# Attention outputs divided in transposed form, token gathers of 128 rows, and a new order of the last quarter in the router, in a fused attention and mixture-of-experts kernel

### Which function is being tuned?

```python
x = layernorm(x + attention(x))       # x: 2 x 1024 x 128, f32
x = layernorm(x + experts(x))

# attention: 16 heads of 8
q = x @ Wq + bq;  latent = x @ Wl + bl
k = latent @ Wk + bk;  v = latent @ Wv + bv
attn = softmax(einsum('bihd,bjhd->bhij', q, k) * 8**-0.5)
out = einsum('bhij,bjhd->bihd', attn, v).reshape(B, S, D) @ Wo + bo

# experts: T = 2048 tokens, E = 32 experts, cap = 80, top 2
ri = concat([xf, stats(xf)], -1)      # mean, std, min, max, l2, share of tiny values
h = gelu(ri @ r1_w.T + r1_b);  probs = softmax(h @ r2_w.T)
topp, topi = top_k(probs, 2)
idx = argsort(-where(routed, probs, -inf), axis=0)[:cap].T   # 80 tokens of each expert
xe = xf[idx];  gate, upv = split(xe @ w_up, 2);  ye = (silu(gate) * upv) @ w_down
out = zeros.at[idx].add(w * ye)
# and 16 adjuncts of two experts each: the same gated form, weighted by 0.05 times the summed w
```

### What does the change do?

1. **Division.** DVE transposes each bank in 32 x 32 blocks into `o_rows`, so that a token is a row and the sum of its head one value beside its 8 outputs; it takes the reciprocal of 16 values in each partition instead of 512, multiplies 16 x 8 values into `acc_rows`, and, once all 32 columns of a batch and row half are there, `join_heads` transposes them back into `acc`. The projection then takes one matmul for a tile of 128 tokens instead of two.
2. **Gathers.** The 32 x 80 token numbers are laid out as 20 columns of 128, by 12 small matmuls with a shifted identity and one more copy on DVE, ahead of the first gather. POOL issues 20 gathers of 128 rows instead of 32 of 80, the first 8 ahead of the scatters (before: 12 of 80). PE transposes chunks of 128 rows: of four groups one takes two chunks and three take one.
3. **Order.** On PE the projection of quarter 3 comes ahead of the hidden layer of quarters 0 to 2 (before: behind two of them), and the transposes of quarter 3 ahead of the logits of quarters 0 to 2; two runs of idle matmuls (8 and 10) are left out. On ACT the squares of quarter 3 come ahead of the three GELUs, and the exponentials of the first 12 tiles of logits behind the transposes of quarter 3. On DVE the subtraction of the maxima of those logits, which stood inside the layer norm of quarter 3, comes behind the statistics of that quarter.

```diff
--- before.py
+++ after.py
@@ -38,7 +38,8 @@
 RING = 8
-GATHERED = 12
+CHUNKS = E * CAP // P
+AHEAD = 8
@@ -75,6 +76,12 @@
+def chunks_of(j):
+
+    last = (EPG * CAP * (j + 1) - 1) // P
+    return range(-(-EPG * CAP * j // P) if j % 4 else last - 1, last + 1)
+
@@ -116,7 +123,8 @@
         ring = sb("ring", [P, RING, WROW])
-        acc = sb("acc", [P, B * HGS // 2, S])
+        acc = sb("acc", [P, B, S])
+        acc_rows = sb("acc_rows", [P, 2, QH // 32, B * 32])
@@ -130,6 +138,7 @@
         ubf, onebf, zerobf = (sb(n, [P, P], BF16) for n in ("ubf", "onebf", "zerobf"))
+        shifted = sb("shifted", [CAP, 3 * P], BF16)
         headbf = sb("headbf", [P, QUAD], BF16)
@@ -151,11 +160,11 @@
         assert nc.sbuf_base >= project_end
-        den = sb("den", [P, 2, QH], F32, attention)
-        part = sb("part", [P, 2, QH], F32, attention)
+        o_rows = sb("o_rows", [P, 2, QH], F32, attention)
+        recip = sb("recip", [P, 2, QH // 32], F32, attention)
         attention.close()
         w2 = sb("w2", [P, NT, 2])
-        gidx, sidx = sb("gidx", [CAP, E], U32), sb("sidx", [CAP, E], U32)
+        gidx, sidx = sb("gidx", [P, CHUNKS], U32), sb("sidx", [CAP, E], U32)
@@ -177,10 +186,11 @@
         hote = [sb(f"hote{k}", [P, NT, 3 * E], BF16, router) for k in range(2)]
-        slots, dest, wrap = sb("slots", [CAP, 3 * E], F32, router), sb("dest", [CAP, E], F32, router), sb("wrap", [CAP, E], F32, router)
+        rows = sb("rows", [P, 2 * CHUNKS], F32, router)
+        slots, dest, wrap = sb("slots", [CAP, 3 * E], BF16, router), sb("dest", [CAP, E], F32, router), sb("wrap", [CAP, E], F32, router)
         router.close()
-        xrow = sb("xrow", [CAP, RING * EPG, D])
-        xg = sb("xg", [P, 2, EPG * CAP])
+        xrow = sb("xrow", [P, CHUNKS // 2, D])
+        xg = sb("xg", [P, RING * EPG * CAP])
         sil = sb("sil", [P, 2, EPG + 1, 2 * CAP])
@@ -194,17 +204,17 @@
                  "pre_loaded pre_scores pre_max pre_T pre_split pre_stored pre_step "
-                 "scores_ready exp_done av_done den_step norm_done v_staged "
+                 "scores_ready exp_done av_done den_step norm_done placed heads_joined v_staged "
                  "x_biased y_ps y_ready0 dev_ready sq_ready var_ready rstd_ready ln_done x1_stored split_step power_set "
...
                  "seg_top seg_topT segT_ready seg_all thr_ready thrT_ps ranked prefix_ps hots_ready slots_ps "
-                 "dispatch_ready xT2_ps xT2_ready mean_ready shift_ready last_done dev_summed summed up_ps silu_done act_ready down_ps y_ready scattered "
+                 "slots_ready rows_ps dispatch_ready xT2_ps xT2_ready mean_ready shift_ready last_done dev_summed summed up_ps silu_done act_ready down_ps y_ready scattered "
                  "zero_set zero_stored out_stored "
...
         routed_in = [sem(f"routed_in{q}") for q in range(4)]
-        x_rows = [sem(f"x_rows{g}") for g in range(RING)]
+        x_rows = [sem(f"x_rows{c}") for c in range(CHUNKS // 2)]
         w_in = [sem(f"w_in{g}") for g in range(RING)]
@@ -469,16 +479,14 @@
-                    pe.wait_ge(s["norm_done"], 2 + (2 * b + 1) * 4 + 2 * ih + 2)
+                    pe.wait_ge(s["heads_joined"], q + 1)
                     if q < 2:
...
                     cols = slice(ih * QH + n * P, ih * QH + (n + 1) * P)
-                    for pair in range(2):
-                        mm = pe.matmul(PS[:, Y_BANK, n * P:(n + 1) * P], acc[:, 2 * b + pair, cols], wo_s[:, :],
-                                       start=(pair == 0), stop=(pair == 1))
+                    mm = pe.matmul(PS[:, Y_BANK, n * P:(n + 1) * P], acc[:, b, cols], wo_s[:, :], start=True, stop=True)
                 if tiles.stop == 4:
@@ -527,15 +535,12 @@
                 transpose_statistics(q)
-            for q in range(2):
+            project(3, slice(0, 4))
+            for q in range(3):
                 hidden(q)
-            project(3, slice(0, 4))
-            hidden(2)
+            transpose_tokens(3)
             for q in range(3):
                 logits(q, EARLY_LOGITS)
-            keep_warm(WARM[2], 3)
-            transpose_tokens(3)
-            keep_warm(WARM[3], 3)
             transpose_statistics(3)
@@ -584,18 +589,29 @@
+            pe.wait_ge(s["slots_ready"], 1)
+            wanted = slots[:, 0:2 * E].rearrange("c (f i r) -> c f i r", f=2, r=8)
+            home = PS[:, 3, 0:2 * CHUNKS].rearrange("p (f i k) -> p f i k", f=2, k=5)
+            for r in range(8):
+                k, off = divmod(CAP * r, P)
+                for upper in range(2 if off + CAP > P else 1):
+                    lo = (1 + upper) * P - off
+                    mm = pe.matmul(home[:, :, :, k + upper], shifted[:, lo:lo + P], wanted[:, :, :, r],
+                                   start=(r == 0), stop=(r == 7), skip_group_check=True)
+            mm.then_inc(s["rows_ps"], 1)
             keep_warm(WARM[7], 6)
...
                 def turn(j):
-                    pe.wait_ge(x_rows[j % RING], 16 * EPG * it + 16 * EPG * (j // RING + 1))
+                    chunks = chunks_of(j % RING)
+                    for c in chunks:
+                        pe.wait_ge(x_rows[c], 16 * it + 16 * (j // RING + 1))
...
                     pe.wait_ge(s["y_ready"], it * RING + j + 1)
-                    for e in range(EPG):
-                        mm = pe.transpose(PS[:, 4 * (j % 2), e * CAP:(e + 1) * CAP], xrow[:, j % RING * EPG + e, :],
-                                          ident[0:CAP, 0:CAP])
+                    for i, c in enumerate(chunks):
+                        mm = pe.transpose(PS[:, 4 * (j % 2), i * P:(i + 1) * P], xrow[:, c, :], ident)
                     mm.then_inc(s["xT2_ps"], 1)
@@ -606,12 +622,12 @@
                             mm = pe.matmul(PS[:, 4 * par + 1 + e, c * CAP:(c + 1) * CAP], w[:, o:o + P],
-                                           xg[:, par, e * CAP:(e + 1) * CAP], start=True, stop=True)
+                                           xg[:, (EPG * j + e) * CAP:(EPG * j + e + 1) * CAP], start=True, stop=True)
                     mm.then_inc(s["up_ps"], 1)
...
                         mm = pe.matmul(PS[:, 4 * par + 3, c * 2 * CAP:(c + 1) * 2 * CAP], w[:, o:o + P],
-                                       xg[:, par, :], start=True, stop=True)
+                                       xg[:, EPG * j * CAP:EPG * (j + 1) * CAP], start=True, stop=True)
                     mm.then_inc(s["up_ps"], 1)
@@ -734,16 +750,16 @@
                 transposed(q)
-            for q in range(3):
-                gelu(q)
             last4 = slice(12, 16)
...
             act.activation(sq[:, last4, :], dev[:, last4, :], ACT.Square).then_inc(s["sq_ready"], 1)
-            router_exp(0)
+            for q in range(3):
+                gelu(q)
             act.wait_ge(s["ln_done"], 4)
...
             transposed(3)
+            router_exp(0)
             gelu(3)
@@ -790,7 +806,8 @@
             for ih in range(2):
-                dve.memset(den[:, ih, :], 1.0).then_inc(s["norm_done"], 1)
+                dve.memset(o_rows[:, ih, :], 1.0).then_inc(s["norm_done"], 1)
+                dve.memset(recip[:, ih, :], 1.0).then_inc(s["placed"], 1)
             for u in range(2):
@@ -898,25 +915,23 @@
                 k = 2 * ih + u
-                steps = it * 10 + 5 * ih + 2 * u
                 dve.wait_ge(s["av_done"], it * 4 * BT + (k + 2) * BT)
-                o = PS[:, 6 + u, :]
-                dve.wait_ge(s["norm_done"], it * 4 + k + 1)
+                dve.wait_ge(s["placed"], it * 4 + k + 1)
                 dve.nop(nofuse=True)
-                dve.stream_shuffle(den[:, u, :], o, [0 if u else 31] * 32).then_inc(s["den_step"], 1)
-                dve.wait_ge(s["den_step"], steps + 1)
-                dve.reciprocal(den[:, u, :], den[:, u, :]).then_inc(s["den_step"], 1)
-                dve.wait_ge(s["den_step"], steps + 2)
-                slot = cst[:, bass.ds(it * 2 + u + C_SLOT, 1)]
-                home = acc[:, bass.ds(it, 1), ih * QH:(ih + 1) * QH].rearrange("p a t -> p (a t)")
-                if u == 0:
-                    dve.scalar_tensor_tensor(home, o, slot, den[:, u, :], ALU.mult, ALU.mult).then_inc(s["norm_done"], 1)
-                else:
-                    dve.scalar_tensor_tensor(part[:, ih, :], o, slot, den[:, u, :], ALU.mult, ALU.mult
-                                             ).then_inc(s["den_step"], 1)
-                    dve.wait_ge(s["den_step"], steps + 3)
-                    dve.wait_ge(s["norm_done"], it * 4 + k + 2)
-                    dve.tensor_tensor(home, home, part[:, ih, :], ALU.add).then_inc(s["norm_done"], 1)
+                dve.transpose(o_rows[:, u, :], PS[:, 6 + u, :]).then_inc(s["norm_done"], 1)
+                rows = o_rows[:, u, :].rearrange("p (j c) -> p j c", c=32)
+                dve.wait_ge(s["norm_done"], it * 4 + k + 3)
+                dve.reciprocal(recip[:, u, :], rows[:, :, DH]).then_inc(s["den_step"], 1)
```

(53 more changed lines are left out.)

### What did one profiled run look like?

One profiled execution on the slowest core, in us unless ns is written; L12 is line 12 of the kernel. 1 busy time (PEld: TensorE's weight loads), 2 busy tenths in 40 slices (PEclk: granted clock), 3 DMA queues, 4 the chain that ended last, 5 costly groups with the idle time before them and its releaser, 6 DMA issues.

```text
span 471.9 us, 9991 instructions
## 1 busy us (share of the span) xinstructions
PE 391.1 (83%) x4004; PEld 191.7 (41%) x4004; DVE 218.0 (46%) x440; ACT 303.0 (64%) x320; POOL 106.7 (23%) x101
## 2 busy tenths in 40 slices
PE   8976999989999899999999999992277898699400
PEld 2622333333333233333343433641133898699400
DVE  4780034422443134421479988499884122112063
ACT  4825999999999999999889898350000132212136
POOL 9200030000000000000011101016003767776502
PEclk9867999999999999999999999877599799969855
DMA  4279599630004220032300000000000177500063
GB/s 135 89 187 223 174 351 424 178 86 18 0 0 100 65 39 0 0 81 63 62 24 24 3 24 1 0 22 1 0 1 11 34 266 263 194 24 11 16 178 89
DMA packets 27011, 40.82 MB, mean 86 GB/s; under 512 B 3784, under 2 KB 16528, under 8 KB 26984
## 3 DMA queue, kind: packets, MB, share of 16 engines
q1 hardware_dynamic: 24872, 38.66, 28.1%
q0 software_dynamic: 2048, 1.72, 1.5%
q10 hardware_dynamic: 64, 0.07, 0.1%
HBM read 31.45 MB, written 9.90 MB: 88 GB/s over the span
## 4 chain that ended last, share of the span: by engine, by line
PE 43%; ACT 21%; issue 19%; DVE 7%; DMA 7%; POOL 2%; ACTq 0%; SPq 0%; POOLq 0%; DVEq 0%
ACT probs L705 18%; PE PS L427 13%; PE PS L448 11%; PE PS L608 5%; PE PS L630 3%; DMA xrow<-x_d,gidx 2%; PE PS L480 2%; PE PS L613 2%; POOL routed_d L1271 1%; PE PS L631 1%; PE PS L524 1%; DMA shift_d<-bound 1%; DMA rt<-routed_d 1%; DVE xres L1160 1%; DMA xT_s<-in_xT 1%
## 5 line engine op out<-in xcount | busy, mean ns | idle before, releaser
L705 ACT ACTIVATE probs<-PS 128x1536 f32<-128x1536 f32 (+1 forms) x176 | 236.1, 1416 | 18.8 <-PE PS L427 16.5
L427 PE MATMUL PS<-qst,kst 96*32 96x512 bf16 x2048 | 143.1, 384 | 15.1 <-ACT probs L705 10.1
L448 PE MATMUL PS<-probs,vst 128*32 128x512 f32 x1024 | 133.2, 596 | 0.3 <-ACT probs L705 0.3
L427 PEld LDWEIGHTS PS<-qst,kst 96*32 96x32 bf16 x2048 | 48.0, 96 | 137.9 <-ACT probs L705 84.2
L906 DVE LOAD_MASK_SELECT den<-PS x16 | 0.2, 14 | 129.9 <-PE PS L448 129.9
L763 ACT ACTIVATE sil<-PS 128x320 f32<-128x320 f32 (+1 forms) x32 | 11.8, 371 | 75.4 <-PE PS L608 72.1
L908 DVE RECIPROCAL den<-den 128x512 f32<-128x512 f32 x16 | 53.6, 3353 | 0.6
L448 PEld LDWEIGHTS PS<-probs,vst 128*32 128x32 f32 x1024 | 31.0, 111 | 28.1 <-ACT probs L705 1.6
L1212 POOL COPY vst<-v_s 128x256 f32<-128x256 f32 x8 | 3.2, 399 | 168.4 <-PE PS L448 134.0
L1265 POOL DMA_INDIRECT xrow<-x_d,gidx x32 | 31.0, 970 | 38.5 <-issue 37.9
L352 PE MATMUL PS<-zero 128*128 128x512 bf16 x121 | 36.4, 466 | 1.4 <-DVE zero L789 1.4
(11 more groups left out here) (207 smaller groups left out, 379.3 us busy)
## 6 DMA issues: line engine op xcount, KB each, us to landing
ring<-in_wgroups SPq DMA_DIRECT2D x16, 960.0 KB, 7.7
kst<-kparts_d SPq DMA_DIRECT2D x24, 192.0 KB
qst<-qparts_d SPq DMA_DIRECT2D x24, 192.0 KB
kparts_d<-k_parts SPq DMA_DIRECT2D x10, 256.0 KB, 4.5
routed_d<-zero SPq DMA_DIRECT2D x8, 256.0 KB, 3.4
rt<-routed_d SPq DMA_DIRECT2D x8, 256.0 KB, 5.1
qparts_d<-q_parts SPq DMA_DIRECT2D x6, 256.0 KB, 5.6
xT_s<-in_xT SPq DMA_DIRECT2D x2, 512.0 KB, 4.8
```

Source lines behind the costliest of these rows:

```text
L427: mm = pe.matmul(PS[strip, 3 * (g % 2) + k % GU, :], kst[u][:, hd, c * P + 32 * j:c * P + 32 * j + 32], qst[u][:, hd, ih * QH:(ih + 1) * Q ...
L448: mm = pe.matmul(PS[32 * hd:32 * hd + 32, 6 + u, :], vst[u][:, c, hd, :], probs[:, of % ERING, k % GU, :], start=(c == 0), stop=(c == BT - 1),
L705: act.activation(probs[:, g % ERING, 0:n, :], PS[:, 3 * (g % 2):3 * (g % 2) + n, :], ACT.Exp, scale=SCALE).then_inc(s["exp_done"], 1)
```

### What were the times without the change?

| | |
|---|---|
| time of the kernel, median of 3 runs | 469.32 us (468.31 to 470.46) |
| time of the profiled execution | 473.78 us |
| span of the profiled execution | 471.9 us |
| PE busy | 391.1 us (83%), 4004 matmuls |
| ACT busy | 303.0 us (64%) |
| DVE busy | 218.0 us (46%) |
| POOL busy | 106.7 us (23%) |
| chain that ended last | PE 43%, ACT 21%, issue 19%, DVE 7%, DMA 7%, POOL 2% |

### What was predicted before the run?

The prediction took POOL's indirect DMAs to hold back PE in the experts' groups and the last quarter's chain to bound the router; 3 (router) + 1 (projections) - 1.7 (index layout) + 11 (groups) = 13 us gave 456 us, range 450 to 463.

### What happened to the run time?

Change in run time: -2.7%.

The kernel after takes 457.74 us (median of 6 runs, 455.74 to 465.89) where the kernel before takes 469.74 us (6 runs): 12.0 us less, ratio 0.973 with a 95% interval of 0.969 to 0.977, which is 12.8 us. A second set of executions gave 457.66 us (6 runs) against 469.46, ratio 0.974 (0.969 to 0.978). Some executions lie over 1.5% above the fastest of their kernel (two of the first six of the kernel after, half of the ten in two of the experiments), and the ratios, and the medians that are said to be of the faster runs, leave them out; since the first profile of the kernel after (span 462.4 us) is of such an execution, it is the profile of the second set (span 456.6 us) that is read here. The profiled execution of before was 4 us above its median, so that the spans differ by 15.3 us.

The account below looks back on a forecast made before the run.

Parts of the forecast that it names:

- Issues of POOL bound the experts' groups: Experts' groups: four indirect DMAs of 1.27 us outlast PE's 3.79 us; with 3.25 issues POOL needs 4.1 us; 11 us gained.
- The waits also cost the clock: Experts' groups: PE falls behind its gathers, waits 3.77 us, then runs 9 us at a granted clock of 0.50.
- A gather of 128 rows costs about what one of 80 does: POOL in the experts' groups: each indirect DMA needs 1.27 us, so 3.25 issues a group need 4.1 us instead of 5.1.
- the rival by which POOL's cost goes by rows: Experts' gathers: 128 rows cost POOL 1.55 us instead of 0.97, waits and low clock stay; 472 us, slower given 0.03.
- The index layout costs 1.7 us: Ahead of the first gather: a copy, small matmuls and their waits are added, 1.7 us lost.
- The router gains 3 us in all: Last quarter's chain: shorter division and layer norm 5 us earlier, less later exponentials and squares; net gain 3 us.
- the later exponentials: Router: subtraction of maxima and first exponentials with their table load stand between statistics and routing, some 3.5 us lost.
- Half as many projection matmuls give perhaps 1 us: Last iteration of attention: the halved projections inside it give perhaps 1 us more.
- The sum: Whole kernel: 3 + 1 - 1.7 + 11 = 13 us gained, 456 us.

### Why was the prediction right, and which term was too small?

The prediction was 456 us (450 to 463) for a kernel that took 469.3; measured were 457.7 us against 469.7. The main cause of the gain is that POOL has fewer indirect DMAs to issue for each group of experts: of two kernels that both have the new division and the old order, the one with gathers of 80 rows took 467.1 us and the one with gathers of 128 rows 457.3. Of 15.3 us between the two profiles compared (471.9 and 456.6 us), 10.5 lie in the experts' groups.

- **Issues of POOL bound the experts' groups: right, with one size too large.** Said was that four issues of 1.27 us a group (5.1 us) hold back a PE that needs 3.79, that 3.25 issues would cost 4.1, and that 11 us would come of it with 4 us of stalls left. In the profiles the groups went from 77.2 to 66.7 us, and the waits of PE for rows inside them from 6.5 to 2.1 us. A group costs POOL 3.75 us and not 4.1: 3.25 is the mean over all 52 issues, but the first eight gathers go out ahead of the scatters, and beside them POOL has three issues for a group, which is just PE's pace (3.75 us). With 12 dummy DMAs put back among the gathers of 128 rows (no other part of the change in either kernel) the groups took 81.1 us and the kernel 479.2 instead of 465.2; with 12 arithmetic operations of POOL of about 1.06 us in their place, which move nothing, the kernel took 473.1. POOL's time is thus the cause of about 8 of these 14 us at least; bytes or the DMA queue can have a share only in the other 6.
- **The waits also cost the clock: right for the longest wait, not shown for the rest.** Before, PE ran at a granted clock of 0.54 from 370 to 377 us, behind a wait of 1.60 us, and at 0.50 from 412 to 421, behind one of 3.77 us; those 16 us are worth about 7.7 us by the clock alone (7 x 0.46 + 9 x 0.50), against 1.7 (6 x 0.28) in the kernel after. With the 4.4 us of waits removed that makes 10.4 of the 10.5 us. The Trainium skill, TensorE: Matmul & The Clock Gate, HAM oscillation, describes it so: compute that is short beside its waits for DMA sends PE back to the low clock, and the next tile starts cold. This trace agrees in part, with 0.50 from 412 to 421 us behind a wait of 3.77 us, as long as PE's work on a group (3.79 us). With the 12 dummy DMAs, too, the clock fell behind a wait of 4.72 us (0.62 from 395 to 408 us). But not every wait does it: with the new division alone the clock stayed at 1.00 behind one of 2.36 us. And waits are not needed for it here: in one execution of the kernel after the clock stood at 0.50 from 295 to 313 us while PE was busy for 17.0 of the 18 us, and again from 363 to 376 us, at the first groups, with no wait for rows inside them. So the low clock at the second group before (370 to 377 us, 3.2 of the 7.7 us) need not come from the gathers.
- **A gather of 128 rows costs about what one of 80 does: right**, and with it the rival by which POOL's cost goes by rows (1.55 us) and the kernel takes 472 us fell: 1024 ns against 970.
- **The index layout costs 1.7 us: a little less.** The stretch from the transpose of the tops to the first rows' transposes grew from 26.2 to 27.5 us, by 1.3, and took 27.5 or 27.6 in every kernel with these gathers.
- **The router gains 3 us in all: right in sum, with the shares uncertain.** It went from 33.2 to 30.3 us. The layer norm did start 5 us earlier relative to attention's end, and the later exponentials gave back what was said. The shorter division (2.1 us on DVE instead of 5.6) starts the layer norm only 0.9 us earlier as long as the projection of the last quarter stands behind two hidden layers on PE; moving it ahead of them gives the other 4.0. Of the 2.9 us, 1.8 stay with the old order put back in the whole change (31.4 us, the kernel 458.1 instead of 457.7), which leaves 1.1 us to the order in these profiles and nothing that the times can tell. Even that is within what one program varies by: another profile of the kernel after has 32.7 us there.
- **Half as many projection matmuls give perhaps 1 us: too small.** This term measured 3.4 us. The exponentials of attention took 250.3 us before and 246.9 after, since ACT waited 6.2 us for PE around three projections and now waits 2.8. PE has 24 matmuls of 275 ns less to do there, 6.6 us; a gain of 1 us is as if nearly all of it were hidden behind ACT, but half of it was not. The work that the division takes off DVE (busy 218.0 us before, 161.9 after) shows in no other wait of ACT inside attention: the 3.4 us between those waits account for the whole stretch.
- **The sum: near, and partly by luck.** 3 + 1 - 1.7 + 11 was 13 us, measured were 12.0 by medians, 12.8 by the ratio and 15.3 between profiles. The 11 us were read from a profile of before that was 4 us above its median, and with more low clock in its groups than another execution had: with the transposed division alone, which leaves the groups as they were, they took 73.2 us instead of 77.2, with nearly the same waits (6.4 and 6.5 us) but 3.3 instead of 7.7 us lost to the clock. Against that the gathers save 6.5 us and not 10.5. A base that was too long and a projection term that was 2.4 us too small went against each other.

What stays open: taken alone, the division (467.1 us, 2.6 less) and the gathers (465.2 us, 4.6 less) add up to 7 us, and together they give 12.5 (457.3 us). In their profiles the two kernels with one part alone reached the first exponentials at 42.4 and 41.7 us, where the kernel before and those with both parts took 38.8 to 39.6; 3 us in each would cover it, but whether that comes from the programs or from chance was not tried. The ten executions with the gathers alone lie between 460.5 and 469.8 us. Low-clock stretches at the first groups, like the one of 13 us in the first profile of the kernel after, would explain the slower ones; the longest of the ten executions with the 12 arithmetic operations had one of 12 us there (0.57 from 369 to 381 us), but no profile of a slower execution with the gathers alone was taken.

### What carries over to other kernels?

Where one engine's queue issues small indirect DMAs in step with a matmul loop, count the issues inside the loop for each turn against the turn's length: each costs 1.2 to 1.3 us here almost whatever its rows, so fewer and fuller ones, up to 128 partitions each, shorten it. Count the low clock beside the waits: here it cost 3.3 us in one execution and 7.7 in another, next to the same 6.5 us of waits. And when an engine on the chain runs with few gaps, read its own timeline for the short waits at the places that a change touches, before calling work on another engine hidden.

### What did the hardware show that was not expected?

- Indirect DMA on POOL: 80 rows 970 ns, 128 rows 1024 ns, and 0.30 us between two of them: 60% more rows for 6% more of POOL's time.
- TensorE fell to a granted clock of 0.50 in the router, where it was busy without long gaps: from 295 to 313 us in one execution, in another of the same program only from 299 to 306 and from 310 to 313 us. What decides between them was not found.
- At the first groups of experts the granted clock was at 0.50 for about 3 to 13 us in seven of eight profiles, right behind the wait for the first rows or a group later, and at 1.00 throughout in the eighth.
- From launch to the first exponentials the same work took between 38.8 and 42.4 us in eight profiles.
